# A graph network's input weights prepared inside the attention's weighted sums

**Profile.** How to read it: one execution, slowest core, us unless ns; L and a number is a source line. 1 busy time by engine, 2 the same in 40 slices (tenths; PEclk the granted TensorE clock), 3 DMA queues, 4 the chain that set the end, 5 groups by cost and what they waited for, 6 DMA issues and landing times. The chain is left out here.

```text
span 3559.0 us, 58437 instructions
## 1 busy us (share of the span) xinstructions
PE 2906.3 (82%) x17260; PEld 2426.5 (68%) x17260; DVE 2133.7 (60%) x3866; ACT 1752.3 (49%) x3559; POOL 1460.0 (41%) x1529
## 2 busy tenths in 40 slices
PE   0899982336573999999999978976987895999998
PEld 0799971224353899999999955745655674888887
DVE  7566666778452555555556423742662475777777
ACT  0556640012151444444444445744755673777777
POOL 0677407770181222222222274356347332333332
PEclk9999995557696999999999999999999997999999
DMA  0555534341563333333333232443343343444443
GB/s 7 162 157 157 152 122 136 116 115 42 158 184 108 116 118 118 118 118 119 120 118 118 83 107 88 142 123 102 112 141 106 97 142 118 148 153 149 149 153 137
DMA packets 245997, 438.68 MB, mean 123 GB/s; under 512 B 36572, under 2 KB 165382, under 8 KB 245846
## 3 DMA queue, kind: packets, MB, share of 16 engines
q1 hardware_dynamic: 158966, 288.02, 25.2%
q0 software_dynamic: 29920, 64.64, 6.8%
q10 hardware_dynamic: 56960, 84.07, 6.5%
HBM read 279.34 MB, written 157.06 MB: 123 GB/s over the span
## 5 line engine op out<-in xcount | busy, mean ns | idle before, releaser
L1218 POOL TENSOR_TENSOR mid_x_buf<-mid_x_buf,mid_bd_b 128x256 f32<-128x256 f32 x320 | 238.3, 782 | 655.3 <-ACT mid_xn L1345 655.3
L1980 POOL TENSOR_TENSOR post_x1o<-post_x1b,post_bb_b 128x1024 f32<-128x1024 f32 x80 | 192.4, 2405 | 379.2 <-DMA post_x1b<-x1b_rows 379.2
L1583 PE MATMUL sum_bank<-sum_h_src,sum_sel_l 128*128 x1056 | 265.0, 395 | 94.2 <-SPq L1552 61.4
L1563 POOL DMA_INDIRECT sum_h_src<-h_rows,packed x294 | 283.9, 966 | 89.5 <-issue 83.5
L1800 POOL TENSOR_TENSOR layer_z<-layer_z,weights_nb_b 128x256 f32<-128x256 f32 x240 | 171.7, 748 | 340.0 <-DVE layer_z L1844 340.0
L1583 PEld LDWEIGHTS sum_bank<-sum_h_src,sum_sel_l 128*128 128x128 f32 x1056 | 191.3, 191 | 169.2 <-issue 147.7
L1612 DVE TENSOR_TENSOR sum_sel_l<-iota_row,pointers 128x512 f32<-128x512 f32 x132 | 91.0, 693 | 287.5 <-PE sum_bank L1583 276.3
L1474 DVE TENSOR_TENSOR mid_hidT_lo<-mid_hid,mid_hidT_hi 128x256 fp32r<-128x256 f32 x160 | 89.2, 557 | 246.3 <-ACT mid_hidT_hi L1360 246.3
L1710 PE MATMUL layer_a_ps<-layer_zT,weights_wa 128*128 128x512 f32 x480 | 218.3, 598 | 1.3 <-DVE layer_aT_lo L1814 1.3
L577 DVE TENSOR_TENSOR pre_xT_lo<-pre_xT_ps,pre_xT_hi 128x1024 fp32r<-128x1024 f32 x80 | 98.0, 1224 | 162.6 <-ACT pre_xT_hi L512 162.6
L1163 PE MATMUL mid_w_ps<-mid_xnT_hi,mid_w_hi 128*128 128x256 f32 x1280 | 182.6, 285 | 1.3 <-DVE mid_xnT_lo L1438 0.9
(11 more groups left out here) (276 smaller groups left out, 8068.4 us busy)
## 6 DMA issues: line engine op xcount, KB each, us to landing
x1b_rows<-mid_x_buf ACTq DMA_DIRECT2D x80, 512.0 KB, 3.4
post_x1b<-x1b_rows SPq DMA_DIRECT2D x80, 512.0 KB, 3.4
pre_x_buf<-in_x_dram SPq DMA_DIRECT2D x79, 512.0 KB, 3.7
mid_x_buf<-in_x_dram SPq DMA_DIRECT2D x79, 512.0 KB, 3.9
out_dram<-post_x1o SPq DMA_DIRECT2D x78, 512.0 KB, 2.6
layer_h_row<-h_rows SPq DMA_DIRECT2D x60, 512.0 KB, 4.4
h_rows<-rows SPq DMA_DIRECT2D x60, 512.0 KB
scores_prow<-pair_pointers SPq DMA_DIRECT2D x44, 256.0 KB, 3.3
```

The source lines that it names most:

```text
L1218: ins = nc.gpsimd.tensor_tensor(x_buf[:, s, n:n + HID], x_buf[:, s, n:n + HID], bd2_b[:, n:n + HID], ALU.add)
L1563: pool.indirect_dma_start(out=h_src[:, i, :], out_offset=None, in_=h_dram, in_offset=bass.IndirectOffsetOnAxis(ap=env.packed[:, i, 0:1], a ...
L1583: nc.tensor.matmul(bank[:, bass.ds(tile & (BANKS - 1), 1), 0:HID], sel[:, k // QUAD % R, u, :], h_src[:, bass.ds(item, 1), :], start=False ...
L1980: nc.gpsimd.tensor_tensor(x1o[:, r, :], x1b[:, u % RB, :], bb_b[:], ALU.add).then_inc(x1o_done.sem, 1)
```

**Starting point.**

| what | value |
| --- | --- |
| time, median of 3 (lowest to highest) | 3558.21 us (3555.6 to 3561.41) |
| profiled execution: time, span | 3560.74 us, 3559.0 us |
| PE, DVE, ACT, POOL busy over the span | 82%, 60%, 49%, 41% |
| sums stage: SyncE's first issue | 899.92 us |
| sums stage: PE starts the fifth quad | 910.50 us |
| input stage: last bias row issued (start, length), issue of the first sums' load | 1103.07 us, 0.43 us; 1103.54 us, 0.43 us |
| input stage: bias row's issue of b2 | 0.51 us |
| input stage: last of the eight loads released PE and DVE | 1107.2 us |

**Task.**

```
# x: (10000, 1024), 12500 edges; first layer: graph attention with 4 heads, hidden 256
alpha = softmax of the edges' scores over each destination
out = segment_sum(alpha[..., None] * xl[src], dst)      # the weighted sums
x = layernorm(x + out.reshape(n, 256) @ W_up)
# second network, input part:
h = layernorm(x, g, b)
h = relu(h @ W1 + b1) @ W2 + b2                          # W1: 1024x512, W2: 512x256
# then 3 layers over the same edges, and an output network
```

**Change tried.** The three weights, g, b and b1 are no longer loaded in `network_inputs` but in the stage before it, the weights into tiles that are held at the far end of SBUF. ScalarE issues the three columns and then 14 chunks of 256 KB (8 of W1, 4 of W_up, 2 of W2) into a ring of three. In the first half's loop, at every third quad from the fifth on, VectorE takes a chunk apart (one pass for the high part, one for the low, W1's with the factor g inside both), and for the eight chunks of W1 TensorE adds the products with b into an unused corner of `under_ps`. `network_inputs` loads only b2 and bd2 ahead of its first pair.

```diff
+def input_weights(nc, ctx):
+
+    w = Env()
+
+    def sb(name, shape, dt=F32):
+        return ctx.enter_context(nc.sbuf_tensor(f"inputs_{name}", shape, dt, side="right"))
+
+    w.b1_col = sb("b1_col", [P, 8])
+    w.wup = [sb(f"wup_{n}", [P, KH, D], F32R) for n in ("hi", "lo")]
+    w.w1 = [sb(f"w1_{n}", [P, KD, MID], F32R) for n in ("hi", "lo")]
+    w.w2 = [sb(f"w2_{n}", [P, KM, HID], F32R) for n in ("hi", "lo")]
+    return w
+
+
+def attention_sums(nc, env, xl_dram, pointers_dram, acc_dram, inputs, input_rows):
...
+        RAW = 3
+        CHUNKS = KD + 2 * KH + KM // 2
+        BIAS = P - 1
+        raw = sb("raw", [P, RAW, MID])
+        g_col = sb("g_col", [P, KD])
+        b_col = sb("b_col", [P, KD])
...
+            def bias(c):
+                pe.wait_ge(raw_in[c % RAW], c // RAW * 16 + 16)
+                if c == 0:
+                    pe.wait_ge(columns_in, 3 * 16)
+                for m in range(KM):
+                    mm = nc.tensor.matmul(under_ps[:, BIAS, m:m + 1], raw[:, c % RAW, m * P:(m + 1) * P], b_col[:, c:c + 1],
+                                          start=False, stop=True, skip_group_check=True)
+                mm.then_inc(bias_done.sem, 1)
...
                 mm.then_inc(below_done.sem, 1)
+                if q >= 4 and (q - 4) % 3 == 0 and (q - 4) // 3 < KD:
+                    bias((q - 4) // 3)
...
+            def fetch(c):
+                u = c % RAW
+                if c >= RAW:
+                    act.wait_ge(raw_apart, 2 * (c - RAW) + 2)
+                    if c - RAW < KD:
+                        act.wait_ge(bias_done.sem, bias_done.after(c - RAW))
+                if c < KD:
+                    act.dma_start(raw[:, u, :], W1[c * P:(c + 1) * P, :]).then_inc(raw_in[u], 16)
+                elif c < KD + 2 * KH:
+                    k, n = (c - KD) // 2, (c - KD) % 2
+                    act.dma_start(raw[:, u, :], W_up[k * P:(k + 1) * P, n * MID:(n + 1) * MID]).then_inc(raw_in[u], 16)
+                else:
+                    k = (c - KD - 2 * KH) * 2
+                    act.dma_start(raw[:, u, :].rearrange("p (k n) -> p k n", k=2),
+                                  W2[k * P:(k + 2) * P, :].rearrange("(k p) n -> p k n", p=P)).then_inc(raw_in[u], 16)
+
+            with nc.allow_non_contiguous_dma("columns of weights"):
+                act.dma_start(g_col[:], ln_g.rearrange("(k p) -> p k", p=P)).then_inc(columns_in, 16)
+                act.dma_start(b_col[:], ln_b.rearrange("(k p) -> p k", p=P)).then_inc(columns_in, 16)
+                act.dma_start(inputs.b1_col[:, 0:KM], b1.rearrange("(k p) -> p k", p=P)).then_inc(columns_in, 16)
+            for c in range(RAW):
+                fetch(c)
             act.wait_ge(opened, 1)
             for j in range(BANKS):
                 put(j)
+            for c in range(RAW, CHUNKS):
+                fetch(c)
             act.wait_ge(shifted.sem, 4)
...
+            def take_apart(c):
+
+                dve.wait_ge(raw_in[c % RAW], c // RAW * 16 + 16)
+                whole = raw[:, c % RAW, :]
+                if c < KD:
+                    hi, lo = [w[:, c, :] for w in inputs.w1]
+                    v.tensor_scalar(hi, whole, g_col[:, c:c + 1], None, ALU.mult).then_inc(raw_apart, 1)
+                    dve.wait_ge(raw_apart, 2 * c + 1)
+                    v.scalar_tensor_tensor(lo, whole, g_col[:, c:c + 1], hi.bitcast(F32), ALU.mult, ALU.subtract).then_inc(raw_apart, 1)
+                else:
+                    if c < KD + 2 * KH:
+                        k, n = (c - KD) // 2, (c - KD) % 2
+                        hi, lo = [w[:, k, n * MID:(n + 1) * MID] for w in inputs.wup]
+                    else:
+                        k = (c - KD - 2 * KH) * 2
+                        hi, lo = [w[:, k:k + 2, :].rearrange("p k n -> p (k n)") for w in inputs.w2]
+                    v.tensor_copy(hi, whole).then_inc(raw_apart, 1)
+                    dve.wait_ge(raw_apart, 2 * c + 1)
+                    v.tensor_tensor(lo, whole, hi.bitcast(F32), ALU.subtract).then_inc(raw_apart, 1)
+
             for q in range(QUADS):
                 if q >= RP:
                     dve.wait_ge(below_done.sem, below_done.after(q - RP))
                 dve.wait_ge(prow_in[q % RP], q // RP * 16 + 16)
                 v.tensor_scalar(selT[:, q % RP].rearrange("p u e -> p (u e)"), prow[:, q % RP, :].bitcast(F32), env.iota_col[:, 0:1], None,
                                 ALU.is_equal).then_inc(selT_done.sem, 1)
+                if q == 4:
+                    dve.wait_ge(columns_in, 3 * 16)
+                if q >= 4 and (q - 4) % 3 == 0 and (q - 4) // 3 < CHUNKS:
+                    take_apart((q - 4) // 3)
             dve.wait_ge(below_done.sem, below_done.after(QUADS - 1))
+            v.tensor_tensor(inputs.b1_col[:, 0:KM], under_ps[:, BIAS, 0:KM], inputs.b1_col[:, 0:KM], ALU.add)
...
-def network_inputs(nc, env, acc_dram, x, W_up, ln_g, ln_b, W1, b1, W2, b2, bd2, x1b_dram, h_dram):
+def network_inputs(nc, env, acc_dram, x, weights, b2, bd2, x1b_dram, h_dram):
...
+        wup, w1, w2, b1_col = weights.wup, weights.w1, weights.w2, weights.b1_col
...
-        LOADS = 8 * 16
+        LOADS = 2 * 16
...
-            sp.dma_start(x_buf[:].rearrange("p s d -> p (s d)"), W1.rearrange("(k p) n -> p k n", p=P)).then_inc(weights_in, 16)
-            sp.dma_start(xn[:], W_up.rearrange("(k p) n -> p k n", p=P)).then_inc(weights_in, 16)
-            sp.dma_start(rows[:], W2.rearrange("(k p) n -> p k n", p=P)).then_inc(weights_in, 16)
-            with nc.allow_non_contiguous_dma("columns of weights"):
-                sp.dma_start(g_col[:], ln_g.rearrange("(k p) -> p k", p=P)).then_inc(weights_in, 16)
-                sp.dma_start(b_col[:], ln_b.rearrange("(k p) -> p k", p=P)).then_inc(weights_in, 16)
-                sp.dma_start(b1_col[:], b1.rearrange("(k p) -> p k", p=P)).then_inc(weights_in, 16)
             sp.dma_start(b2_b[:], b2.partition_broadcast(P)).then_inc(weights_in, 16)
             sp.dma_start(bd2_b[:], bd2.partition_broadcast(P)).then_inc(weights_in, 16)
             sp.dma_start(acc[:, 0], acc_dram[0:PAIR, :].rearrange("(t p) d -> p t d", p=P)).then_inc(acc_in[0], 16)
-            sp.wait_ge(split, 7)
...
-            pool.wait_ge(bias_done, 1)
-            for k in range(KD):
-
-                w = x_buf[:].rearrange("p s d -> p (s d)")[:, k * MID:(k + 1) * MID]
-                nc.gpsimd.tensor_scalar(w, w, g_col[:, k:k + 1], None, ALU.mult).then_inc(gained, 1)
...
-            pe.wait_ge(weights_in, LOADS)
-
-            whole = x_buf[:].rearrange("p s d -> p (s d)")
-            for m in range(KM):
-                for k in range(KD):
-                    mm = nc.tensor.matmul(w_ps[0][:, m:m + 1], whole[:, k * MID + m * P:k * MID + (m + 1) * P],
-                                          b_col[:, k:k + 1], start=(k == 0), stop=(k == KD - 1))
-            mm.then_inc(bias_done, 1)
-            pe.wait_ge(split, 7)
...
-            dve.wait_ge(weights_in, LOADS)
-
-            parts = ((wup, xn[:]), (w2, rows[:]), (w1, x_buf[:].rearrange("p s (k n) -> p (s k) n", n=MID)))
-            for i, (w, whole) in enumerate(parts):
-                if w is w1:
-                    dve.wait_ge(gained, KD)
-                v.tensor_copy(w[0][:], whole).then_inc(split, 1)
-                dve.wait_ge(split, 2 * i + 1)
-                v.tensor_tensor(w[1][:], whole, w[0][:].bitcast(F32), ALU.subtract).then_inc(split, 1)
-            dve.wait_ge(bias_done, 1)
-            v.tensor_tensor(b1_col[:], w_ps[0][:, 0:KM], b1_col[:], ALU.add).then_inc(split, 1)
-            dve.wait_ge(split, 7)
...
+            dve.wait_ge(weights_in, LOADS)
             rest_o(0)
```

More of the change, by code:

```diff
@@ L912, in _ @@
             chain.link(v.tensor_copy(low[:, :, 2, :], off[:]))
-def attention_sums(nc, env, xl_dram, pointers_dram, acc_dram):
+def input_weights(nc, ctx):
[8 more added lines that the diff above has]
+def attention_sums(nc, env, xl_dram, pointers_dram, acc_dram, inputs, input_rows):
     with ExitStack() as ctx:
@@ L936, in attention_sums @@
         bank = ps("bank", [P, BANKS, 512])
+        RAW = 3
[4 more added lines that the diff above has]
+        b_col = sb("b_col", [P, KD])
+        raw_in = [sem(f"raw_in{u}") for u in range(RAW)]
+        columns_in = sem("columns_in")
+        raw_apart = sem("raw_apart")
+        bias_done = done("bias_done")
         flattened = sem("flattened")
@@ L1028, in put @@
                 nc.scalar.activation(bank[:, j % BANKS, 0:ACC], begin[:, j % BANKS, :], ACT.Copy).then_inc(bank_set.sem, 1)
+            W1, W_up, W2, ln_g, ln_b, b1 = input_rows
+            def fetch(c):
[19 more added lines that the diff above has]
+                fetch(c)
             act.wait_ge(opened, 1)
@@ L1091, in network_inputs @@
         sb, ps, sem, done = stage.sb, stage.ps, stage.sem, stage.done
-        wup = [sb(f"wup_{n}", [P, KH, D], F32R) for n in ("hi", "lo")]
-        w1 = [sb(f"w1_{n}", [P, KD, MID], F32R) for n in ("hi", "lo")]
```

(23 more changed lines are left out.)

**Predicted.** TensorE was taken to set the pace of the sums' first half, with all engines waiting on weight preparation between stages: 3558.2 - 45.3 + 13.8 + 5 + 1 = 3532.7 us, taken as 3533; range 3519 to 3547.

**Outcome.** Run time went down by 1.2%.

The kernel with the change took 3515.03 us (median of 4, 3511.69 to 3518.12) beside 3557.43 us before (median of 4, 3555.6 to 3561.41): ratio 0.9876, 95% interval 0.9864 to 0.9888, so 42.4 us less. The forecast was 3533 us with a range of 3519 to 3547.

The account below looks back on a forecast made before the run.

Parts of the forecast that it names:

- What is removed: Between the two stages: the first division starts some 5 us into the stage instead of 50.31 us; 45.3 us leave the path.
- The bias products, +13.8 us: First half of the sums: 64 matmuls stand in TensorE's queue, about +13.8 us, less if register loads pass under them.
- The columns and the first chunk, +5 us: Start of the sums: three columns take 10.85 us to issue on ScalarE, first chunk lands at 915; +5 us once.
- VectorE, +1 us: First half of the sums: both passes of 14 chunks fit into VectorE's idle time; +1 us added.
- DMA, nothing: First half of the sums: a 256 KB chunk per three slower quads asks no higher rate than 209 GB/s; nothing added.
- The forecast of a slower kernel by contention: First half: chunks queue ahead of pointers' loads, quads go from 1.26 to 2.5 us, +50 us, 3583 us; slower 0.03.

Follow-up runs that it names:

- GpSimd's fills: The changed kernel with no loads, passes or products in the sums stage, GpSimd filling the weights with zeros there: 3525.07 us, ratio to before 0.9901.
- ScalarE's 29 writes of the same zeros: The changed kernel with no loads, passes or products in the sums stage, ScalarE writing zeros into the weights: 3511.54 us, ratio to before 0.9863.

**Why the prediction was right in its direction and wrong in what comes back.**

The main cause of the measured outcome: ahead of the input stage's first pair, all engines stood for 50.3 us until weights were loaded, multiplied and split; with the change it is 5.8 us. These 44.5 us left the path, and the same work in the first half of the weighted sums brought back only 1.2 us of its stage (190.1 to 191.3 us). 3557.4 - 44.5 + 1.2 = 3514.1 us; 3515.0 was measured (medians of four). With that work left out of the sums stage altogether the kernel took 3511.54 us and the stage 189.5 us, so the change had already taken nearly all that there was to take. With only the weights' tiles put at the far end of SBUF the kernel took 3558.85 us, so the gain is not their place. The two traced executions, from which the stages are read, lie 49 us apart and not 42.4: 2.3 us of that lie between the first and the last division of the input stage (856.2 and 853.9 us) and 4.1 us behind it, where both kernels do the same; over all eight traces that last part varies from 1558.3 to 1564.5 us.

- **What is removed: right.** 45.3 us were forecast to leave the path, 44.5 did. The first sums landed 5.0 us after their issue began, not the 4.1 us that a bias row had taken.
- **The bias products, +13.8 us because they stand in TensorE's queue: this step failed.** They cost nothing: without them the first half took 64.1 us, with them 64.1 us. The prediction took TensorE for the limit, rightly, but read its 0.65 us of matmuls and 0.61 us of idle per quad (a group of four matmuls whose operands and target are picked by registers) as work of the array and a wait ahead of it, so that anything more would come on top. What sets the pace is TensorE's issue, at 1.26 us a quad. The array itself needs some 0.4 us for three quads: with the products issued twice (3515.52 us), the three quads' twelve matmuls ran behind them in one row, most often in 0.61 to 0.75 us, and the cycle of three quads and a chunk stayed at 3.9 us. Of 3.8 us in three quads some 3.4 were free, and the products once need 1.84. The bound is shown by the products issued three times (3522.18 us): 5.26 us of them per cycle, PE busy for 10.00 of 10 us, cycle 5.44 us, stage 10 us longer. The prediction did say "less if the next quad's register loads pass under them"; it gave that no number, and this term is 13.8 of the 18 us by which the forecast of 3533 us was off. How the 1.26 us divide between register loads and the issue of the matmuls was not tried. The Trainium skill, in the table that opens "TensorE: Matmul & The Clock Gate", gives TensorE a queue of 64 instructions beside 8 for VectorE. That is in line with what the runs show, the twelve matmuls of three quads issued while 16 to 24 matmuls of the products ran ahead of them.
- **The columns and the first chunk, +5 us: failed.** The 10.85 us of issue of the three columns (g, b and b1) were taken over from the place where they had stood, behind 3.5 MB of weights on the same queue. On ScalarE, with nothing ahead of them there, they took 0.43, 0.61 and 2.29 us. That the loads ahead made them slow wasn't tried by itself. The fifth quad did start 1.5 us later in its stage and the sixth 2.4 us, but they waited for their pointers' loads: in the first 15 us of the stage these landed 5.2 us after issue, where it had been 3.8 (medians), beside the columns and three chunks of 256 KB. With all moved work left out, the fifth quad started at 10.57 us, as before (10.58). Which of the moved loads did it, and whether they could start later for nothing, was not tried.
- **VectorE, +1 us, and DMA, nothing: small, as forecast, but the DMA for another reason.** VectorE was busy 6.4 of 10 us, below full; a W1 chunk's two passes took 0.48 and 0.75 us, where 0.55 us and at most as much again were forecast. The DMA carried 281 GB/s instead of 209, so the statement that the chunks would ask for no higher rate was wrong, as the quads did not slow down. Over the whole half pointers landed 4.4 us after issue instead of 3.8 (medians), and VectorE waited 26.7 us for them instead of 19.7; but its selectors run up to four quads ahead, and before it had waited 16.6 us for TensorE, where it now waits 0.2. Most of the delay went there. Leaving out all moved work gave 2.7 us of the first half back; leaving out the products alone gave nothing, so the 2.7 us belong to loads and passes, which were not told apart. Only 0.3 us of them fall behind the sixth quad.
- **Not foreseen: 1.5 us came back in the second half**, which is 2.7 us later at its start and 1.2 us at its end. Two kernels whose first half was 11 and 14 us longer than before, one in which GpSimd's fills held up a selector and one with the products three times, show the same: 1.1 and 2.4 us less in the second half. The kernels without the products and with nothing moved also had 0.8 and 0.7 us less, so part of the 1.5 us is the scatter between traces. Why was not tried.
- **The forecast of a slower kernel by contention**, a quad at 2.5 us, had no part: the cycle of three quads and a chunk took 3.9 us, 1.3 us a quad.

**What to carry to other kernels.**

Where an engine is the limit of a loop, ask whether its array or its issue is: a gap of constant length before each group, with "issue" among the releasers and operands picked by registers, may be room in which more work of the same engine can run for nothing, until its sum with the groups' own work packed together reaches the loop's period. Here that room was some 3.4 us in 3.8. A prologue in which all engines wait is worth nearly its full length when its work moves into such a loop: here 44.5 of 50.3 us, the rest being the load that stays. And the issue time of a DMA may differ in its new place: here three column loads took 10.85 us of issue behind other loads and 3.4 us on an empty queue, and the cause was not tried.

**What the runs showed of the hardware that was not expected.**

- Matmuls with register operands, 1.26 us per four at the pace of issue, ran twelve in 0.47 to 0.75 us (once in 1.04) when they had been issued ahead of time, at the same granted clock of 0.50, which is 1.2 GHz.
- With the products three times, PE was busy 10.00 of 10 us, nearly all of it with products of one column each, and the granted clock stayed at 0.50 (1.2 GHz) in the stretch from 920 to 950 us.
- Fills by GpSimd held up VectorE: a pass of 0.49 us that began at 910.62 us took 11.85 us beside seven fills from 909.9 to 922.2 us without a break, and ended 0.3 us behind the last; the three passes behind it took 1.2 us. The Trainium skill, "SBUF — State Buffer", section "SBUF: two separate sides", calls the pair of ports that the two engines share "an **exclusive lock**, not a bandwidth split", held for a whole instruction. The trace agrees, and shows that the pass did not get in between two fills either.
- ScalarE's 29 writes of the same zeros in that half held up nobody: the first half took 61.4 us, as in the kernel before.
